# One-hots by node kept in DRAM, row parts summed on VectorE, edge one-hots made in bf16 and widened on ScalarE

### What is the reference?

```python
def rgcn_conv(x, src, dst, edge_type, W, root, bias):      # twice; 8 relations
    x_src = x[src]
    msg = zeros(E, 16)
    for r in range(8):
        msg = msg + where((edge_type == r)[:, None], x_src @ W[r], 0)
    cnt = zeros(N, 8).at[dst, edge_type].add(1.0)
    norm = 1.0 / maximum(cnt[dst, edge_type], 1.0)
    return segment_sum(msg * norm[:, None], dst) + x @ root + bias
...
xi, xj = x[edge_src], x[edge_dst]                          # reaction
msg = edge_vals[:, None] * xi * xj / (5.0 + 0.9 * xi + 0.1 * xj)
f = 0.1 + x * (1 - x / 5) * (x - 1) + segment_sum(msg, edge_src)
```

### What was edited?

Relational pass 1 still builds `ohsT` on VectorE, and now SyncE stores each unit of it to a DRAM table; pass 2 and the reaction load the one-hots from there into `srcT`, and TensorE gathers from that buffer. VectorE reads the three parts straight from PSUM with one `tensor_reduce` for each half unit; ScalarE's copies and GpSimd's adds of the relational passes are gone. The edge one-hot is built in bf16 from two bf16 operands, laid out with the chunk as the innermost dimension, in all three passes; in the relational passes ScalarE copies it into the f32 buffer that the scatter reads.

```diff
+        onehots_d = dram("onehots_d", [UNITS, P, UCH * P], BF16)
...
-        rows3 = lay([2, UCH, 3 * CH])
...
-        recs_b = lay([NCH], BF16)
-        ohe_b = lay_rea([2, UCH, P], BF16)
+        recs_b = lay([2, NCH], BF16)
+        ohe_b = lay([2, P, UCH], BF16)
+        lanes_b = lay([P, UCH], BF16)
...
+            def store_onehots(u):
+                sp.wait_ge(S("ohsT_made"), u + 1)
+                sp.dma_start(onehots_d[u, :, :], ohsT[:, u % 2, :]).then_inc(S(f"row_out{u % 2}"), 16)
+
+            def load_onehots(n):
+                u = n % UNITS
+                last = n - 3
+                sp.wait_ge(S("gathered"), 2 * last + (1 if last >= 2 * UNITS else 2))
+                sp.wait_ge(S(f"row_out{u % 2}"), rows_stored(u % 2) + 16 * (u // 2 + 1))
+                sp.dma_start(srcT[:, n % 3, :], onehots_d[u, :, :]).then_inc(S(f"srcT_in{n % 3}"), 16)
...
# GpSimd
-            def add_parts(to, three, n):
-                g.tensor_tensor(to, three[:, :, 0:CH], three[:, :, CH:2 * CH], ALU.add).then_inc(S("rows_half"), 1)
-                pool.wait_ge(S("rows_half"), n + 1)
-                g.tensor_tensor(to, to, three[:, :, 2 * CH:3 * CH], ALU.add).then_inc(S("rows_summed"), 1)
...
# TensorE, relational passes
-                            pe.wait_ge(S("ohsT_made"), n + 1)
+                            if l == 0:
+                                pe.wait_ge(S("ohsT_made"), n + 1)
+                            else:
+                                pe.wait_ge(S(f"srcT_in{n % 3}"), 16 * (n // 3 + 1))
                             if n or half:
-                                pe.wait_ge(S("rows3_copied"), 2 * n + half)
-                            gather(n, half, 7, ohsT, cols).then_inc(S("gathered"), 1)
+                                pe.wait_ge(S("rows_summed"), 2 * n + half)
+                            gather(half, 7, srcT[:, n % 3, :] if l else ohsT[:, n % 2, :], cols).then_inc(S("gathered"), 1)
                         if u:
                             pe.wait_ge(S("spread_made"), 2 * (n - 1) + half + 1)
-                            pe.wait_ge(S("ohe_made"), n)
+                            pe.wait_ge(S("ohe_widened"), n)
...
# TensorE, reaction
-                    pe.wait_ge(S("ohsT_made"), n + 1)
+                    pe.wait_ge(S(f"srcT_in{n % 3}"), 16 * (n // 3 + 1))
...
# ScalarE, relational passes
-                    for half in range(2):
-                        if n >= 2:
-                            act.wait_ge(S("rows_summed"), 2 * (n - 2) + half + 1)
-                        act.wait_ge(S("gathered"), 2 * n + half + 1)
-                        a.copy(rows3[:, n % 2, half * SPLIT:(half + 1) * SPLIT, :],
-                               ps[:, 7, 0:SPLIT * 3 * CH].rearrange("p (c k) -> p c k", c=SPLIT)).then_inc(S("rows3_copied"), 1)
+                    if n >= 2:
+                        act.wait_ge(S("unit_summed"), n - 1)
+                    act.wait_ge(S("ohe_made"), n + 1)
+                    a.copy(ohe[:, n % 2, :, :], ohe_b[:, n % 2, :, :].rearrange("p e c -> p c e")).then_inc(S("ohe_widened"), 1)
...
# VectorE
+            def edge_rows(n, u, index):
+                v.tensor_tensor(ohe_b[:, n % 2, :, :], lanes_b, bc(index[:, u * UCH:(u + 1) * UCH].unsqueeze(1), [P, P, UCH]),
+                                ALU.is_equal).then_inc(S("ohe_made"), 1)
...
+            v.tensor_copy(lanes_b, bc(iota_f[:, :].unsqueeze(2), [P, P, UCH]))
+            v.tensor_copy(recs_b, recs.rearrange("p j k -> p k j")[:, 0:2, :])
...
-                    if u + 1 < UNITS:
+                    if l == 0 and u + 1 < UNITS:
                         src_turned(u + 1)
-                    edge_rows(n, u, ohe, iota_f[:, :], recs[:, u * UCH:(u + 1) * UCH, 1:2])
+                    if n >= 2:
+                        dve.wait_ge(S("ohe_widened"), n - 1)
+                        dve.wait_ge(S("unit_summed"), n - 1)
+                    edge_rows(n, u, recs_b[:, 1, :])
                     for half in range(2):
                         cols = slice(half * SPLIT, (half + 1) * SPLIT)
-                        dve.wait_ge(S("rows_summed"), 2 * n + half + 1)
+                        dve.wait_ge(S("gathered"), 2 * n + half + 1)
+                        done(v.tensor_reduce(got[:, n % 2, 0, cols, :],
+                                             ps[:, 7, 0:SPLIT * 3 * CH].rearrange("p (c q k) -> p c k q", c=SPLIT, q=3), AX.X, ALU.add),
+                             "rows_summed", 2 * n + half + 1)
...
# VectorE, reaction
-                turned_rows(n, n, ohsT, srcT, "srcT_in", "ohsT_made")
...
-                edge_rows(n, u, ohe_b, iota_b[:, :], recs_b[:, u * UCH:(u + 1) * UCH].unsqueeze(2))
+                dve.wait_ge(S("unit_summed"), n - 1)
+                edge_rows(n, u, recs_b[:, 0, :])
```

More of the change, by code:

```diff
@@ L360, in three_parts @@
             return ps[:, 2 * k:2 * k + 2, 0:SPLIT * 3 * CH].rearrange("p h (c q o) -> p h c q o", c=SPLIT, q=3)
-        recs_b = lay([NCH], BF16)
-        ohe_b = lay_rea([2, UCH, P], BF16)
+        recs_b = lay([2, NCH], BF16)
+        ohe_b = lay([2, P, UCH], BF16)
+        lanes_b = lay([P, UCH], BF16)
+        assert lay_rea.at <= rel_at + 2 * 2 * UCH * P
         msg = lay([2, UCH, 3 * CH], BF16)
@@ L389, in logits_of, with rows_stored @@
             return terms[:, t % 2, :, :].rearrange("p s (i q o) -> p s q i o", i=CH, q=2)[:, :, 0]
+        def rows_stored(k):
+            return 32 * ((NWIN + 1 - k) // 2)
         def hsrc_count(t):
@@ L598, in load_row @@
                   .then_inc(S(f"{sem}{n % 3}"), 16)
-            for n in range(3 * UNITS):
-                load_row(0, srcT, n % UNITS, n, "ohsT_made", n - 2, "srcT_in")
+            def store_onehots(u):
[7 more added lines that the diff above has]
+                sp.dma_start(srcT[:, n % 3, :], onehots_d[u, :, :]).then_inc(S(f"srcT_in{n % 3}"), 16)
+            for u in range(UNITS):
+                load_row(0, srcT, u, u, "ohsT_made", u - 2, "srcT_in")
+                if u >= 3:
+                    store_onehots(u - 3)
+            for u in range(UNITS - 3, UNITS):
+                store_onehots(u)
+            for n in range(UNITS, 3 * UNITS):
+                load_onehots(n)
                 if n >= 2 * UNITS:
@@ L683, in _ @@
                     load_groups(b + 2)
-            def add_parts(to, three, n):
-                g.tensor_tensor(to, three[:, :, 0:CH], three[:, :, CH:2 * CH], ALU.add).then_inc(S("rows_half"), 1)
-                pool.wait_ge(S("rows_half"), n + 1)
-                g.tensor_tensor(to, to, three[:, :, 2 * CH:3 * CH], ALU.add).then_inc(S("rows_summed"), 1)
-            for m in range(4 * UNITS):
-                n, cols = m // 2, slice(m % 2 * SPLIT, (m % 2 + 1) * SPLIT)
-                pool.wait_ge(S("rows3_copied"), m + 1)
-                if n >= 2:
-                    pool.wait_ge(S("spread_made"), m - 3)
-                add_parts(got[:, n % 2, 0, cols, :], rows3[:, n % 2, cols, :], m)
         @block.tensor
@@ L1011, in registers, with gather @@
                     skip_runtime_bounds_check_because="the table holds block numbers that the DVE clamps to the last block")[1]
-            def gather(n, half, bank, rowsT, cols):
+            def gather(half, bank, rowsT, cols):
                 for c in range(half * SPLIT, (half + 1) * SPLIT):
-                    mm = pe.matmul(ps[:, bank, c % SPLIT * 3 * CH:(c % SPLIT + 1) * 3 * CH], rowsT[:, n % 2, c * P:(c + 1) * P],
+                    mm = pe.matmul(ps[:, bank, c % SPLIT * 3 * CH:(c % SPLIT + 1) * 3 * CH], rowsT[:, c * P:(c + 1) * P],
                                    h3.rearrange("p b c -> p (b c)")[:, bass.ds(cols[c], 3 * CH)], start=True, stop=True)
@@ L1064, in _ @@
                     for half in range(2):
-                        mm = gather(n, half, half, ohsT, cols)
+                        mm = gather(half, half, srcT[:, n % 3, :], cols)
                     mm.then_inc(S("gathered"), 1)
@@ L1070, in _ @@
                     for half in range(2):
-                        mm = gather(u, half, 2 + half, ohdT, [at[c // GRP] for c in range(UCH)])
+                        mm = gather(half, 2 + half, ohdT[:, u % 2, :], [at[c // GRP] for c in range(UCH)])
                     mm.then_inc(S("gathered"), 1)
@@ L1078, in _ @@
                     for c in range(UCH):
-                        mm = pe.matmul(sums3[:, bass.ds(to[c], 3 * CH)], ohe_b[:, n % 2, c, :], msg[:, (u - 1) % 2, c, :],
+                        mm = pe.matmul(sums3[:, bass.ds(to[c], 3 * CH)], ohe_b[:, n % 2, :, c], msg[:, (u - 1) % 2, c, :],
                                        start=False, stop=False, skip_group_check=True)
@@ L1846, in parts_of_h, with turned_rows @@
                 done(v.tensor_copy(h3[:, :, 2 * CH:3 * CH], hres), "h3_made", n)
-            def turned_rows(n, m, to, rows, sem, made):
+            def turned_rows(m, to, rows, sem, made):
                 dve.wait_ge(S(f"{sem}{m % 3}"), 16 * (m // 3 + 1))
```

(38 more changed lines are left out.)

### What does the profiler show before the change?

How to read it: one execution, slowest core, us unless ns; L and a number is a source line. 1 busy time by engine, 2 the same in 40 slices (tenths; PEclk the granted TensorE clock), 3 DMA queues, 4 the chain that set the end, 5 groups by cost and what they waited for, 6 DMA issues and landing times.

```text
span 6410.8 us, 79948 instructions
## 1 busy us (share of the span) xinstructions
PE 4126.3 (64%) x24589; PEld 2740.4 (43%) x24589; DVE 5285.2 (82%) x7719; ACT 1867.0 (29%) x3874; POOL 2996.1 (47%) x2522
## 2 busy tenths in 40 slices
PE   3633333336687888888888655488888888555554
PEld 1422222223344333333333222178777787444443
DVE  8577777774325999999999899899977998699999
ACT  1167777771101333333333222111111111111111
POOL 3777777700004555555555465367756776000000
PEclk6555555558886888888888777789988998555555
DMA  1111111110001111111111111122212222233331
GB/s 38 37 39 28 29 28 28 28 63 2 0 3 26 46 46 46 46 47 48 47 47 46 33 27 26 51 83 87 83 58 74 84 85 81 83 107 116 107 115 68
DMA packets 192200, 342.44 MB, mean 53 GB/s; under 512 B 71443, under 2 KB 116134, under 8 KB 191295
## 3 DMA queue, kind: packets, MB, share of 16 engines
q1 hardware_dynamic: 130095, 315.83, 14.6%
q0 software_dynamic: 61712, 21.50, 2.5%
HBM read 267.74 MB, written 75.91 MB: 54 GB/s over the span
## 4 chain that ended last, share of the span: by engine, by line
DVE 39%; PE 25%; POOL 15%; issue 15%; ACT 3%; DMA 1%; DVEq 0%; SPq 0%; POOLq 0%; ACTq 0%
POOL sorted_d L634 12%; PE ps L1042 7%; DVE arena L1712 5%; PE ps L845 5%; PE ps L905 4%; DVE arena L1855 3%; PE ps L991 3%; DVE arena L1850 2%; DVE arena L1924 2%; DVE arena L1918 2%; DVE arena L1734 2%; DVE arena L1723 2%; POOL arena L689 2%; DVE arena L1584 2%; PE ps L1015 2%
## 5 line engine op out<-in xcount | busy, mean ns | idle before, releaser
L644 POOL DMA_INDIRECT arena<-h_tab,arena x808 | 885.5, 1096 | 1371.1 <-DMA h_tab<-nodes 686.6
L634 POOL DMA_INDIRECT sorted_d<-arena x808 | 859.5, 1064 | 302.2 <-issue 256.8
L905 PE MATMUL ps<-arena,ident 128*128 128x512 f32 x1616 | 913.4, 715 | 107.9 <-DVE arena L1741 107.9
L1042 PE MATMUL ps<-arena 128*128 128x128 f32 x6000 | 815.5, 295 | 46.2 <-DVE arena L1879 41.0
L1042 PEld LDWEIGHTS ps<-arena 128*128 128x128 f32 x6000 | 759.1, 206 | 61.3 <-issue 56.0
L1015 PE MATMUL ps<-arena 128*128 x6000 | 549.3, 205 | 292.4 <-issue 277.9
L1584 DVE TENSOR_TENSOR arena<-arena,ps 128x128 f32 x1500 | 429.1, 286 | 246.4 <-PE ps L816 81.1
L1015 PEld LDWEIGHTS ps<-arena 128*128 128x128 bf16 x6000 | 431.8, 105 | 424.7 <-issue 334.0
L687 POOL TENSOR_TENSOR arena<-arena 128x160 f32<-128x160 f32 x300 | 428.4, 1428 | 394.7 <-ACT arena L1293 393.9
L1712 DVE TENSOR_TENSOR arena<-ps,arena 128x1024 f32<-128x1024 f32 (+1 forms) x504 | 574.3, 1187 | 31.9 <-PE ps L886 16.8
L1879 DVE TENSOR_TENSOR arena<-arena 128x1280 f32<-128x1280 bf16 x300 | 511.9, 1706 | 83.1 <-POOL arena L689 83.1
(11 more groups left out here) (379 smaller groups left out, 7088.4 us busy)
## 6 DMA issues: line engine op xcount, KB each, us to landing
arena<-rows_d SPq DMA_DIRECT2D x300, 640.0 KB, 3.9
comb_d<-arena SPq DMA_DIRECT2D x101, 384.0 KB, 2.8
feat_d<-nodes SPq DMA_DIRECT2D x101, 200.0 KB
arena<-feat_d SPq DMA_DIRECT2D x101, 200.0 KB
arena<-h_tab,arena POOLq DMA_INDIRECT x983, 2.7
sorted_d<-arena POOLq DMA_INDIRECT x808
arena<-fresh_d SPq DMA_DIRECT2D x101, 64.0 KB, 2.8
ef_d<-in_edge_attr_dram SPq DMA_DIRECT2D x1, 6445.0 KB
```

What stands on the lines that cost most here:

```text
L634: g.indirect_dma_start(sorted_d, bass.IndirectOffsetOnAxis(idx[:, c:c + 1], axis=0), rec[:, s, t, :], None).then_inc(S(f"scattered{t % 2}" ...
L644: g.indirect_dma_start(hsrc[:, t % 3, s, :], None, h_tab[0], bass.IndirectOffsetOnAxis(from_i[:, c:c + 1], axis=0)).then_inc(S(f"hsrc_in{t ...
L905: mm = pe.matmul(ps[:, 4, :], ident[:, :], terms[:, t % 2, slot, :], start=slot == 0, stop=slot == SLOTS - 1)
L1042: mm = pe.matmul(acc[:, bass.ds(to[c // GRP], P)], ohe[:, (n - 1) % 2, c, :], spread[:, (n - 1) % 2, c, :], start=False, stop=False, skip_ ...
```

### What were the times without the change?

| what | value |
|---|---|
| time, median of 3 runs (lowest to highest) | 6409.02 us (6407.07 to 6414.77) |
| the profiled execution's own time, its span | 6412.65 us, 6410.8 us |
| busy over the span | DVE 82%, PE 64%, POOL 47%, PEld 43%, ACT 29% |
| relational pass 1: scatter matmuls from 4183.3 to the read of their sums at 4768.0 | 75 units, 7.80 us each |
| relational pass 2: first to last scatter matmul seen, 4844.8 to 5430.8 | 7.81 us per unit |
| reaction: start of one unit's sum matmuls to the next, 5904.33 to 5916.20 | 11.87 us per unit |
| stretch 5100 to 5250 (pass 2), of 150 us | DVE busy 141.23, PE 131.93, POOL 113.74; granted clock 0.93 |
| stretch 5750 to 5900 (reaction), of 150 us | DVE busy 145.59, PE 81.94, POOL 0.00; granted clock 0.50 |
| edge one-hot in f32 (L1855), 128x2560 | mean 3034 ns, x150 |
| load of block numbers into TensorE's registers (L1009) | median 1357 ns, x525 |

### What did the forecast say?

The prediction took TensorE, close behind VectorE, to bound the kernel once VectorE's work shrank. From 6409 us it took 82 for the relational passes and 99 for the reaction, added 4 for the start: 6232 us, range 6150 to 6310 us.

### Faster or slower?

Faster: a run takes 2.8% less time than it did.

The changed kernel takes 6230.6 us, median of 4 runs (6227.61 to 6231.44), against 6411.9 us for the kernel before on the same chip: a ratio of 0.9717, 95% interval 0.9700 to 0.9734. The forecast of 6232 us meets it to 1.4 us. The terms of its sum were not as exact as that: two of them missed in opposite directions.

What follows compares the result with a forecast made beforehand.

Steps and rivals of the forecast that it cites:

- ScalarE's widening: Relational passes: ScalarE's copy of the bf16 one-hot into the f32 buffer, estimated at 2.3 us, not on the path.
- The one-hot's price: VectorE, all three passes: the bf16 edge one-hot put at 1.45 us, between the bf16 turn and the reaction's bf16 one-hot.
- TensorE as the new limit: All three passes: TensorE limits what a shorter VectorE can give, at 7.26 us a relational unit and 10.55 us a reaction unit.
- The relational passes: Both passes go from 7.80 to about 7.26 us a unit, 150 times 0.55 us, 82 us less.
- The reaction: VectorE falls from 11.87 to 9.6 us, but TensorE needs 10.55 us; 1.3 us for each of 75 units, 99 us less.
- Start: Start of the kernel: larger tables cost 4 us.
- The slower way that was feared: One-hot stays 2.83 us, VectorE reaches 9.4 and 8.5 us in passes 1 and 2; some 6515 us; slower given 0.08.

### Why was the prediction right in its sum, and which terms missed?

The main cause of the 181 us is the edge one-hot in packed bf16. With the old one-hots put back in all passes (and so without ScalarE's widening), and all else of the change kept, the kernel took 6412.9 us, 0.9998 of the time before. On VectorE the one-hot fell from 2.82 us (3.03 us mean before, beside GpSimd's adds) to 1.49 us in each of 225 units.

**The one-hot's price held.** The prediction put it at 1.45 us, between two rows; it is 1.49. In the reaction both forms were bf16, 2826 ns with the node number repeated along the innermost dimension and 1490 ns with it laid out there, so layout alone nearly halved it. The Trainium skill, "VectorE: DVE Perf Modes", section "What auto-detection actually checks", has a two-tensor operation run at two elements a cycle when every tensor is 16-bit with step one; these two figures agree with it.

**TensorE as the new limit held.** With VectorE's work cut further, by leaving out half of each edge one-hot (0.7 us a unit) and the reaction's reciprocal (2.15 us), the time fell by only 10 us. With TensorE's register loads and address operations made once for each pass, it fell to 6007.8 us, a gain of 223 us.

**The relational passes were mis-sized.** The prediction took 7.26 us for both, 82 us less, from one unit in which TensorE never waited for VectorE. Measured were 7.40 and 7.34 us, 65 us less (29.5 + 35.6). That unit was neither a floor nor a mean. In pass 2 of the changed kernel three units in four take some 7.25 us at full clock and the fourth 6.67 us, as one of its register loads takes 0.59 instead of 1.24 us. But 13 of 74 units run in part at the lower level of TensorE's clock and take 8.67 us. In pass 1 VectorE's work still costs some 4 us: with that work cut the pass took 550.9 instead of 555.2 us.

**The clock had no term.** TensorE ran at the lower level for 79 us of pass 2 before and for 45 us after. Its busy time fell by 16.5 us for the same matmuls, and its idle time by 19.2 us, as the waits for VectorE's spread went (19.3 us before). So the removed waits are about half of that pass's gain, and matmuls at a higher granted clock (0.96, before 0.93) the other half. With the old one-hots put back the granted clock of pass 2 was 0.92; why it follows the one-hots is not shown.

**The reaction was mis-sized the other way.** The prediction had 10.55 us a unit and 99 us less; measured were 10.19 us and 122.8 us less. Its terms came from one unit, and most were long ones. The gap ahead of the gathers is 2.54 us on average, not 2.73 (2.58 before the change), the gathers take 3.7 us and not 3.84, and the load ahead of the sum cost 1.22 us instead of 1.36. Against this the sum takes 2.75 us on average and not 2.62. Its weights are now read with a step of 20 elements, and a load of them takes 146 instead of 104 ns, yet the mean sum grew only from 2.71 us.

**Start.** 6.5 us more were measured, 4 us were forecast. The three misses, 17 us too much gain in the passes, 24 us too little in the reaction and 2 us too little at the start, cancel to within 5 us; the forecast's precision is partly luck.

**ScalarE's widening** was put at 2.3 us and takes 4.84. It runs beside a unit of 7.34 us, and no engine waits for it in the trace of the changed kernel. It did come onto the path of pass 2 once TensorE's register loads were out of the way, at 5.85 us a unit.

**The other two parts of the change.** Turning the one-hots by node on VectorE in every pass costs 22 us, all in the reaction. Putting GpSimd's adds back costs 48 us, all in pass 1. There TensorE's register loads took 30 us longer and its matmuls 20.6 us longer at a granted clock of 0.92; the turns, made a unit ahead, did not hold it. These margins are no shares of the 181 us. With the old one-hots both parts together came to nothing: pass 1 was 44.8 us slower than before the change (8.39 against 7.80 us a unit, with the sum on VectorE behind the long one-hot), pass 2 9.4 us slower, and the reaction 57.1 us faster. The packed one-hot without either of the other parts was not tried.

**The slower way that was feared**, a one-hot that stays at 2.83 us beside the sums on VectorE, is what the kernel with the old one-hots ran. It was priced at 6515 us and took 6413: pass 1 at 8.39 us a unit and not 9.4, pass 2 at 7.94 and not 8.5, since VectorE waits only some 0.6 us a unit for gathers (45.6 us in pass 1).

### What carries over to other kernels?

When two engines both stand near full, price the second one's unit, issue gaps included, before counting the first one's saving; it caps the gain, as it did here in all three passes. For a comparison on VectorE, look which operand repeats along the innermost dimension: moving the repeat to an outer dimension nearly halved it here with the type unchanged. Take the terms of a stage from a mean over many units, slow clock included: one undisturbed unit was 0.1 us short of the mean, and three terms of another unit together 0.5 us long.

### What was not expected of the hardware?

- In the reaction the 40 gather matmuls of a unit take 3.7 to 3.8 us at a granted clock of 0.50. With the block numbers loaded once for all units the same 40 matmuls took 1.89 us at the same granted clock, so half of that time is not the matmuls. The trace of the changed kernel shows where it goes: 20 weight loads with an address operation (46 ns) ahead of each take 2.58 us, and the next 20, with one for every four, 0.85 us.
- A register load of 20 block numbers takes 1.36 us. One of 5 numbers takes 0.59 us in every fourth unit and 1.24 us in the others, and TensorE's gap ahead of the gathers follows it (2.03 or 2.69 us in the reaction). What sets the two lengths is not shown.
- With GpSimd's adds put back, 45 of pass 1's register loads took 1.45 to 2.67 us, and none above 1.45 us in the changed kernel. All 45 ran while the DMA engines were over 60% busy, but so did 57 loads of the changed kernel that stayed below 1.45 us; the cause stays open.
- A ScalarE copy of 2560 bf16 elements read with a step of 20 elements takes 4.84 us, 1.9 ns an element, where the casts in this trace with neighbouring elements take 0.6 us for 512, 1.2 ns an element with their fixed part. The same step makes the bf16 weight load of the sum 40% longer (146 against 104 ns).
- The stores and loads of the one-hots put the DMA share of pass 1 from 0.23 to 0.58, and pass 1 with the store took 555.2 us against 553.6 us without: the DMA traffic cost next to nothing there.
